# Edge stage: one semaphore that TensorE raises once in each micro-step, in place of one for each kind of product

**Trace summary.** The page is one execution under the profiler, slowest core; times in us unless marked ns, Lnnn a source line. Parts: engine busy times, 40 slices in busy tenths (PEclk is TensorE's granted clock), DMA queues, the critical chain, the costliest instruction groups (busy, mean ns, idle before and its releaser), DMA issues. The chain is left out here.

```text
span 2222.9 us, 45726 instructions
## 1 busy us (share of the span) xinstructions
PE 1902.3 (86%) x12641; PEld 1371.3 (62%) x12641; DVE 1748.4 (79%) x3515; ACT 1475.4 (66%) x4918; POOL 1213.1 (55%) x1183
## 2 busy tenths in 40 slices
PE   7878888888888778888888884898999589999997
PEld 3433333333333566666666663676988479999997
DVE  7479889988998988989899987797999854444442
ACT  1357767877777578888898885786555255555554
POOL 0277777766777667777777771684000024444443
PEclk9979889998999778999999996899999789999999
DMA  8688887877878778788788885794011372122221
GB/s 229 194 241 246 248 244 230 254 225 229 247 239 240 226 211 251 237 257 258 238 254 253 261 254 158 232 316 145 19 32 32 114 265 37 31 37 37 32 35 19
DMA packets 227732, 406.06 MB, mean 183 GB/s; under 512 B 58973, under 2 KB 129810, under 8 KB 227522
## 3 DMA queue, kind: packets, MB, share of 16 engines
q0 software_dynamic: 83712, 250.84, 39.7%
q1 hardware_dynamic: 120852, 116.88, 17.3%
q10 hardware_dynamic: 22957, 35.95, 4.4%
HBM read 345.66 MB, written 58.83 MB: 182 GB/s over the span
## 5 line engine op out<-in xcount | busy, mean ns | idle before, releaser
L826 POOL DMA_INDIRECT ring<-kv_tab,idx x904 | 915.4, 1013 | 332.7 <-issue 272.1
L1170 ACT ACTIVATE val<-ring,val 128x64 f32<-128x64 f32 x1808 | 475.7, 339 | 7.4 <-DVE part L928 6.7
L885 DVE TENSOR_TENSOR ring<-ring,tile_bank 128x1024 f32<-128x1024 f32 x226 | 274.1, 1213 | 6.5 <-ACT tile_bank L1160 4.3
L890 DVE TENSOR_REDUCE score<-ring 128x16 f32<-128x1024 f32 x226 | 267.9, 1209 | 0.0
L1286 PE MATMUL tile_bank<-q_win,spread 128*128 128x256 f32 x452 | 164.5, 450 | 106.6 <-DVE val L914 104.0
L2240 POOL DMA_INDIRECT out<-e_yw,to_row x56 | 120.4, 2150 | 221.5 <-DVE e_yw L2267 205.0
L2225 POOL DMA_INDIRECT xr<-rows,from_row x56 | 57.6, 1028 | 286.3 <-issue 286.0
L2316 PE MATMUL e_h<-e_xT,e_now 128*128 128x128 f32 x1792 | 210.9, 277 | 0.7 <-DVE e_now L2257 0.7
L2316 PEld LDWEIGHTS e_h<-e_xT,e_now 128*128 128x128 f32 x1792 | 206.1, 193 | 1.1 <-DVE e_now L2257 1.1
L2331 PE MATMUL e_yps<-e_now,e_hT 128*128 128x256 f32 x896 | 202.5, 380 | 0.0
L2281 ACT ACTIVATE e_now<-e_w_all 128x2048 f32 x56 | 106.9, 1912 | 131.2 <-PE e_yps L2331 131.2
(11 more groups left out here) (424 smaller groups left out, 4682.9 us busy)
## 6 DMA issues: line engine op xcount, KB each, us to landing
g_ring<-parts SPq DMA_DIRECT2D x137, 260.0 KB, 4.4
parts<-part ACTq DMA_DIRECT2D x113, 260.0 KB
q_win<-q_tab SPq DMA_DIRECT2D x226, 128.0 KB
e_w_all<-L_ffn_W SPq DMA_DIRECT2D x16, 1024.0 KB, 11.9
ring<-kv_tab,idx POOLq DMA_INDIRECT x904
kv_tab<-kv_t SPq DMA_DIRECT2D x25, 224.0 KB
blocks<-t SPq DMA_DIRECT2D x216, 5.0 KB
blocks<-t SPq DMA_DIRECT2D x216, 0.0 KB
```

The lines of the kernel that those rows point to most:

```text
L826: pool.indirect_dma_start(out=ring[:, n % RING, g * L + e, :], out_offset=None, in_=t.kv_tab, in_offset=bass.IndirectOffsetOnAxis(ap=idx[n ...
L885: dve.tensor_tensor(k, k, bcast(q_ps[g].unsqueeze(1), 128, L, F), ALU.mult).then_inc(q_read[g], 1)
L890: dve.tensor_reduce(score[:, :, g, :], ring[:, n % RING, g * L:(g + 1) * L, 0:F].rearrange("p s (h d) -> p s h d", h=HG), AX.X, ALU.add).t ...
L1170: one = act.activation(val[n % 2][:, 1, e, h, 0:DG], ring[:, n % RING, L + e, F + h * DG:F + (h + 1) * DG], ACT.Copy, scale=val[n % 2][:, ...
```

**Old kernel.**

| | before |
|---|---|
| time, median of 3 runs | 2232.91 us (2228.31 to 2238.98) |
| profiled execution | 2224.61 us, span 2222.9 us |
| busy: PE, DVE, ACT, POOL | 1902.3, 1748.4, 1475.4, 1213.1 us |
| 200 to 800 us (keys): PE, DVE, ACT, POOL busy | 499.79, 543.95, 432.75, 428.99 us |
| 800 to 1400 us (queries): the same | 489.03, 532.40, 478.78, 414.26 us |
| granted TensorE clock in these two | 0.91, 0.89 |

**Reference program.**

```python
q = (feat @ Wq).reshape(N, H, D)                      # N 3125, H 4, D 64
k, v = (feat_c @ Wk).reshape(N, H, D), (feat_c @ Wv).reshape(N, H, D)
e = einsum('ehd,ehd->eh', k[src], q[dst]) / sqrt(H * D)
ex = exp(e - segment_max(e, dst)[dst])
a = ex / segment_sum(ex, dst)[dst]
ft2 = segment_sum(v[src] * a[..., None], dst)
...
kv_mod = einsum('bhni,bhnj,bhne->bhije', kn, kn, vN)  # mix: H 8, D 32
y = A * einsum('bhni,bhnj,bhije->bhne', qn, qn, kv_mod) + scale ** 2 * Bc * einsum('bhnd,bhde->bhne', qn, kv) + scale ** 4 * Cc * vsum
...
xn = _layernorm(x)
x = x + gnn(xn, src, dst) + mix(xn)
x = x + experts(_layernorm(x))
```

**Change tried.** Semaphores of single kinds of product are gone, or are used for the first products alone. In each micro-step the last matmul that TensorE issues raises `stepped`. A table worked out ahead (`raises`) tells how high it stands after each micro-step, and each consumer waits for the height of the step in which its product was issued. The products, their order, and TensorE's own waits stay as they were. Cut to its core:

```diff
+def key_step(u, k):
+    return 9 * (u + 1) + k
+
+
+def query_step(u, k):
+    return Q_MICRO + 9 * (u + 1) + k
+
+
+def has_products(i):
+
+    now, soon = micro_steps_of(i), micro_steps_of(i + 1)
+    return (any(kind == "k" and (u >= 0 or k in (2, 5, 7)) or kind == "coef" and (k == 1 - KEEP or 0 <= k <= HM)
+                or kind == "q" and (k > 0 if u >= 0 else k == 7) or kind == "end" and k == 2 for kind, u, k in now)
+            or any(kind in "kq" and u >= 0 and k < HM for kind, u, k in soon))
+
+
+def raises():
+
+    done, count = {}, 0
+    for n in range(TILES + 1):
+        for c in range(4):
+            for i in micros(n, c):
+                edges = i == micros(n, c)[-1] and c in (1, 2) and n + 1 < TILES
+                count += has_products(i) or edges
+                done[i] = count
+    return done
...
+        def after_step(eng, i):
+
+            wait(eng, stepped, steps_to[i])
+
+        def after_rows_found(eng, n):
+            if 0 <= n < AHEAD:
+                eng.wait_ge(found, n + 1)
+            elif n >= AHEAD:
+                after_step(eng, micros(n - AHEAD, 1)[-1])
+
+        def after_nodes_found(eng, n):
+            if 0 <= n < AHEAD:
+                eng.wait_ge(local_found, n + 1)
+            elif n >= AHEAD:
+                after_step(eng, micros(n - AHEAD, 2)[-1])
+
+        def after_q_of_rows(eng, n, g):
+            if n == 0:
+                eng.wait_ge(q_ready[g], 1)
+            elif n > 0:
+                after_step(eng, micros(n - 1, 1 + g)[-1])
...
-                dve.wait_ge(q_ready[g], n + 1)
+                after_q_of_rows(dve, n, g)
...
-                dve.wait_ge(late_ready, u * 2 + kind + 1)
+                if u == 0:
+                    dve.wait_ge(late_ready, kind + 1)
+                else:
+                    after_step(dve, key_step(u - 2, (2, 5)[kind]))
...
-                dve.wait_ge(slv_ready, u * 4 + kind + 1)
+                after_step(dve, key_step(u, (0, 2, 4, 5)[kind]))
...
-                act.wait_ge(found, n + 1)
+                after_rows_found(act, n)
...
-                        act.wait_ge(kf_ready, u * HM + k + 1)
+                        after_step(act, i - 1)
...
-                act.wait_ge(y_summed, u + 1)
+                after_step(act, query_step(u, 8))
...
-                mm.then_inc(late_ready, 1)
+                return mm
...
-                mm.then_inc(slv_ready, 1)
+                return mm
...
-                    pe.matmul(kf_ps[k % 2], k_.turned_parts[u % 2][:, k, 0:TP], x.pair3[:, :], start=True, stop=True).then_inc(kf_ready, 1)
+                    return pe.matmul(kf_ps[k % 2], k_.turned_parts[u % 2][:, k, 0:TP], x.pair3[:, :], start=True, stop=True)
...
             def k_last(u, k):
+                mm = None
                 if u >= 0 and k in (0, 2, 4, 5):
                     kind = (k + 1) // 2
                     wait(pe, slv_read, u * 4 + kind)
-                    sums(u, kind)
+                    mm = sums(u, kind)
                 if u >= 0 and k > 0:
                     h = k - 1
                     pe.wait_ge(kphi_ready, u * HM + h + 1)
                     half, own = divmod(h, 4)
                     at = slice(32 * own, 32 * own + 32)
-                    pe.matmul(gT_ps[half][at, :], v1[u % 2][:, h, 1:V1], phi_k[h % 2], start=False, stop=(u == NT - 1),
-                              skip_group_check=True).then_inc(g_ready, 1)
+                    mm = pe.matmul(gT_ps[half][at, :], v1[u % 2][:, h, 1:V1], phi_k[h % 2], start=False, stop=(u == NT - 1),
+                                   skip_group_check=True)
                 if k in (2, 5) and u + 2 < NT:
-                    late(u + 2, k // 3)
+                    mm = late(u + 2, k // 3)
                 if k == 7 and u + 1 < NT:
                     wait(pe, slv_read, 4 * (u + 1))
-                    k_.pe_turn(pe, u + 1, t.identb).then_inc(k_.turned, 1)
+                    mm = k_.pe_turn(pe, u + 1, t.identb)
+                return mm
...
-            def mix_last(i):
+                        mm = coef(k)
+                return mm
+
+            def mix_last(i, mm):
                 for kind, u, k in micro_steps_of(i):
                     if kind == "k":
-                        k_last(u, k)
+                        mm = k_last(u, k) or mm
                     elif kind == "q":
-                        q_last(u, k)
+                        mm = q_last(u, k) or mm
                     elif kind == "end" and k == 2:
-                        project(NT - 1)
+                        mm = project(NT - 1)
                 for kind, u, k in micro_steps_of(i + 1):
                     if kind == "k":
-                        k_pairs(u, k)
+                        mm = k_pairs(u, k) or mm
                     elif kind == "q":
-                        q_pairs(u, k)
+                        mm = q_pairs(u, k) or mm
+                assert (mm is not None) == (steps_to[i] > steps_to.get(i - 1, 0))
+                if mm is not None:
+                    mm.then_inc(stepped, 1)
 
             pe.wait_ge(iotas, IOTAS)
             for n in range(AHEAD):
-                find_rows(n)
-                find_nodes(n)
+                find_rows(n).then_inc(found, 1)
+                find_nodes(n).then_inc(local_found, 1)
             pe.wait_ge(fixed, 2)
             for sums_ps in gT_ps:
                 pe.matmul(sums_ps, beside[0:1, :], x.pair3[0:1, :], start=True, stop=False, skip_group_check=True)
             for kind in range(2):
-                late(0, kind)
+                late(0, kind).then_inc(late_ready, 1)
             pe.wait_ge(where_read, AHEAD)
             pe.wait_ge(gap_ready, AHEAD)
             for g in range(G):
-                q_of_rows(0, g)
+                q_of_rows(0, g).then_inc(q_ready[g], 1)
             for n in range(TILES + 1):
                 for c in range(4):
                     *whole, last = micros(n, c)
                     for i in whole:
-                        mix_first(i)
-                        mix_last(i)
-                    mix_first(last)
+                        mix_last(i, mix_first(i))
+                    mm = mix_first(last)
                     if c == 1 and n + 1 < TILES:
-                        q_of_rows(n + 1, 0)
+                        mm = q_of_rows(n + 1, 0)
                     if c == 1 and n + AHEAD < TILES:
-                        find_rows(n + AHEAD)
+                        mm = find_rows(n + AHEAD)
                     if c == 2 and n + 1 < TILES:
-                        q_of_rows(n + 1, 1)
+                        mm = q_of_rows(n + 1, 1)
                     if c == 2 and n + AHEAD < TILES:
-                        find_nodes(n + AHEAD)
-                    mix_last(last)
+                        mm = find_nodes(n + AHEAD)
+                    mix_last(last, mm)
```

More of the change, by code:

```diff
@@ L626, in __init__ @@
         (self.order, self.squared, self.logged, self.rooted, self.scaled, self.rounded, self.rest_ready, self.middle, self.split,
-         self.turned, self.ready) = (s.sem(f"{name}_{x}") for x in (
-             "order", "squared", "logged", "rooted", "scaled", "rounded", "rest_ready", "middle", "split", "turned", "ready"))
+         self.ready) = (s.sem(f"{name}_{x}") for x in (
+             "order", "squared", "logged", "rooted", "scaled", "rounded", "rest_ready", "middle", "split", "ready"))
     @staticmethod
@@ L695, in act_turn_out @@
     def act_turn_out(self, act, u):
-        act.wait_ge(self.turned, u + 1)
         act.activation(self.turned_parts[u % 2][:, :, 0:TP], self.turn_ps[:, :, 0:TP], ACT.Copy).then_inc(self.ready, 1)
@@ L805, in stage_edges_and_mix @@
         late_ready, late_read = s.sem("late_ready"), s.sem("late_read")
[L806 to L810, removed]
+        ksq_ready, v1_ready, kphi_ready, g_kept, g_read, slv_read, fixed = (
+            s.sem("k_" + n) for n in ("sq", "v1", "phi", "g_kept", "g_read", "slv_read", "fixed"))
+        m_half, c_order, coef_ready = (s.sem(n) for n in ("m_half", "coef_order", "coef_ready"))
+        qT_ready, qphi_ready, log_ready, inv_ready, y_ready, biased_ready = (
+            s.sem("q_" + n) for n in ("T2", "phi", "log", "inv", "y", "biased"))
         scratch = Unit.scratch(s)
@@ L815, in stage_edges_and_mix @@
                   x.q_factor[:, :])
+        stepped, steps_to = s.sem("pe_stepped"), raises()
         block = s.block()
+        def after_step(eng, i):
[15 more added lines that the diff above has]
+                after_step(eng, micros(n - 1, 1 + g)[-1])
         @block.gpsimd
@@ L832, in next_blocks @@
             def next_blocks(n):
-                wait(sp, found, n - NBUF + 1)
+                after_rows_found(sp, n - NBUF)
                 load_blocks(sp, t, n, blocks_in[n % NBUF])
@@ L837, in load_q @@
                 for g in range(G):
-                    wait(sp, q_ready[g], n - 1)
+                    after_q_of_rows(sp, n - 2, g)
                 for g in range(G):
@@ L871, in compare @@
```

(70 more changed lines are left out.)

**Predicted.** The prediction took VectorE's chain over a tile of edges to set the pace. Later waits (+2 to +6 us) against fewer increments (0 to 5 us back) summed to about zero: 2234 us, within 2219 to 2247 eight times in ten.

**After the run.** New time over old: 1.0105, so slower.

| | before | after |
|---|---|---|
| time, median | 2230.06 us (10 runs, 2220.92 to 2238.98) | 2252.69 us (10 runs, 2246.43 to 2262.58) |
| ratio of after to before, 95% interval | | 1.0105 (1.008 to 1.013) |
| profiled execution; span | 2224.61 us; 2222.9 us | 2253.28 us; 2251.6 us |
| busy: PE, DVE, ACT, POOL | 1902.3, 1748.4, 1475.4, 1213.1 us | 1910.4, 1748.8, 1477.8, 1216.8 us |

The account below looks back on a forecast made before the run.

Parts of the forecast that it names:

- more growth of VectorE's waits than it saw: Edge stage, rival to the slower side: VectorE's waits grow beyond the estimate, giving 2246 us; slower by over 0.5% had 0.23.
- What does grow is the wait for the late projections.: VectorE, let go at L1320 instead of L1293, goes on 0.2 to 0.3 us later at 22 waits: +2 to +6 us.
- ScalarE ... its edge work comes behind such a square: ScalarE already squares pair products that were last of their step, edge work following; its waits do not grow.
- An increment costs nothing that I can see.: TensorE: products follow 0.21 us apart with or without an increment; some 850 fewer give back 0 to 5 us.

**Why the prediction was wrong.**

The forecast was 2234 us, no change; the kernel went from 2230.06 to 2252.69 us, ratio 1.0105 (1.008 to 1.013). The forecast gave 0.23 to a loss of over 0.5%, by more growth of VectorE's waits than it saw; it named no place for that, and ScalarE had no part in it.

**The main cause.** A semaphore that is raised at the last product of a micro-step lets every consumer of an earlier product go late. It cost time where the consumer had work to do in the meantime, and that work now stands behind the wait. Two such delays were put alone into the kernel before, with all its increments kept. Moving only VectorE's waits for the column sums and late projections to the pair product behind them took 2243.01 us against 2231.65. Letting only ScalarE wait for the next group's transposes at 12 tiles before it settles the row positions took 2239.31 us against 2228.11. These are 11.4 and 11.2 us, each about half of the measured 22.6 us. With column sums, late projections, output projection, seven coefficient products and ScalarE's 12 waits given their own semaphores again, and everything else left on the shared one, the changed kernel took 2232.39 us, 1.0017 (0.9995 to 1.0038) times the kernel before. So the shared semaphore as such costs nothing that was measured.

The lengths of the three stretches, from one profiled execution of each of the eight kernels, agree. No single pair is clear of the spread between executions, but the groups do not overlap. In the queries the five in which ScalarE's six waits there were late took 555.0 to 564.4 us (558.1 where nothing else was late), and the three in which they were not took 551.9 to 552.3. In the coefficients the three that waited on the shared semaphore took 57.5 to 58.2 us, the five others 52.7 to 54.2. In the keys the two in which VectorE's sums and late projections were both late took 646.5 and 649.1 us, the three that had both given back 634.5 to 639.3, and the two that never had them late 631.8 and 632.7.

**"What does grow is the wait for the late projections."** This is the step that failed first. The prediction gave 0.2 to 0.3 us more for each of 22 waits, 2 to 6 us in all, and named no work that the later release would push back. It passed over the column sums, for which VectorE had stood only 1.0 us; the lines that it showed leave out the two additions that ran beside the projection. VectorE adds the sums just ahead of the late projection that it waits for. Before, the addition (0.41 us, or twice 0.28) ran while TensorE still made the projection; after, it waits for the same last product as the projection does, and comes behind it. VectorE's waits there grew from 34.4 to 51.7 us, the keys from 631.8 to 646.5 us, and the delay alone was worth 11.4 us.

**"ScalarE ... its edge work comes behind such a square",** and so does not wait longer. This is the second step that failed, a term put at nothing. It is true in most tiles and false in 12: where the micro-step has no square at its head, because it is the last of a group, ScalarE settles the row positions first. Their product now shares its increment with the transposes. ScalarE stands up to 3.8 us, its 0.5 us of settling moves behind the wait, and the copy of the transposes starts 1.45 in place of 1.08 us after they start. With VectorE's waits given back alone the changed kernel took 1.0069 times the kernel before beside it (1.0048 to 1.009); with these 12 given back too, 1.0017 (0.9995 to 1.0038), a step of about 11.6 us.

**The coefficients and the output projection** were not in the sum. The coefficients took 58.2 us in place of 53.7, since the product that VectorE subtracts is not the last of its step; with seven of these waits on their own semaphore it was 54.2 us. Given back together with the output projection's, they brought the median from 2251.64 to 2245.61 us; the intervals of the two ratios (1.0071 to 1.0147, 1.0048 to 1.009) overlap, so the size is not clear of noise. The output projection by itself is not shown to matter: VectorE still stood 12.8 us for it with a semaphore of its own.

**"An increment costs nothing that I can see."** No run speaks against this, and the 0 to 5 us that were to come back were not seen. Before, TensorE raised 1321 times in this stage, counted from the code, after 483 times. In the run that returned to 2232.39 us it raised 672 times, 649 fewer than before, and was not faster. Some waits were still on the shared semaphore there, so a small gain that they use up is not ruled out. The Trainium skill, TensorE: Matmul & The Clock Gate, section "The cost: per-tile semaphore tail", gives 26.3 ns for each increment in a train of small products; by that figure 649 fewer would be an estimate of 17 us of TensorE's time. This case shows no such gain: at full clock the product behind the second edge product of a tile (256 columns) started 0.20 to 0.21 us after it in most places, with an increment on it before and without one after.

**The size.** ScalarE's settling is 0.5 us, and the copy behind it started 0.37 us later; at 12 places that is under 5 us, and the runs say about 11. What enlarges it is not shown. The clock can have a part in it. The mean granted clock of the whole program was 0.914 without the 12 waits given back (0.920 in the kernel before beside it) and 0.921 with them (0.921). In the queries of the changed kernel's profile, cut at VectorE's maximum of each tile, 35 of the 52 tiles ran at the granted clock of before within 0.03 and took 0.9 us less in sum; the other 17 took 9.9 us more. But with 0.10 as the bound it is 45 tiles with 10.6 us more, and 7 with 1.6 us less, so this split is no proof. With only VectorE's waits delayed in the kernel before, the mean clock was 0.919 against 0.920, and 11.4 us were lost all the same. Nor is it told apart whether the clock makes the loss or follows from idle time. The Trainium skill, TensorE: Matmul & The Clock Gate, section "Part 1: The HAM clock gate", says that how busy the array has been sets the clock. The trace agrees at a coarse scale: in the changed kernel's keys TensorE was busy 535 of 647 us at a granted clock of 0.91, in its coefficients 40.9 of 58.2 us at 0.63.

**What stays open.** The parts do not add up in both directions. The column sums and late projections cost 11.4 us when delayed alone, but given back alone they brought 1 us (2251.64 us, with runs from 2240.7 to 2272.57), though the keys of its profiled execution were 7 us shorter. That the other delays hide them, or that the clock does, was not told apart. Nor was the output projection tried without the coefficients. The waits of VectorE for the q products and those of SyncE stayed on the shared semaphore in every changed kernel; within the interval of 1.0017 (0.9995 to 1.0038) they can still cost a few us.

**What to carry to other kernels.**

Before merging semaphores, list for each consumer what it does between its own product and the last product of the merged step. A wait of nearly zero in the trace (1.0 us at the column sums here) is no evidence that it may be delayed: if a long wait of the same engine follows it, the work between the two was hidden, and will stand in the open. Raise a semaphore of its own wherever a consumer starts ahead of the step's last product, and share only among those that wait for the last one anyway. Look through all phases of a schedule whose parts drift against one another; the costly case may come at one tile in nine.

**What was not expected of the hardware.**

- 649 fewer increments on TensorE made no difference that could be measured (1.0017, 0.9995 to 1.0038).
- The time changed by more than the delay that was put in: ScalarE's 12 waits, each worth some 0.4 us where it stands, cost 11.2 us when delayed alone and gave about 11.6 us when given back. Why is not shown.
- Executions of the same code can differ by more than the effect that is looked for. In three profiled executions whose code in the queries is the same, the queries took 555.0, 561.2 and 564.4 us, with granted clocks of 0.93, 0.91 and 0.90. In another three, in which nothing was late in the queries on ScalarE, they took 551.9, 552.0 and 552.3 us.
